# Rotary partners and head placement moved by SBUF-to-SBUF copies, low parts of rotated queries and keys computed on GpSimd

## The edit

The two products with cosine and sine are both made by VectorE from PSUM (the sine table has its signs exchanged), and the product with the sine is carried to the neighbouring partitions by two SBUF-to-SBUF transfers of 64 partitions. GpSimd adds the two, and later computes the low part as well, over 128 partitions in one operation. ScalarE makes a rotated unit's high part in one operation of 128 partitions. Since an operation of 128 partitions can't put each head where `q_stack` and `k_twice` want it, transfers do: four for each rotated query group, three for each key group (two before). The high part of a query lies in `xn` until then. The crossed keys get one ScalarE and one VectorE operation of 128 partitions in place of two of 64. The units Q and K of groups 0 to 3 change places in the slots, K now coming first, and the partners and the third norm are given a tile that shares memory with the context (`ct_spare`). The first key and query group of the first sequence keep the shuffle.

```diff
 UNITS = {
-    0: [("Q", 2, 0, LATE)],
-    1: [("V", 0, 0, LATE)],
-    2: [("K", 2, 0, LATE)],
+    0: [("V", 0, 0, LATE)],
+    1: [("K", 2, 0, LATE)],
+    2: [("Q", 2, 0, LATE)],
     3: [],
-    4: [("Q", 3, 0, LATE)],
-    5: [("V", 1, 0, LATE)],
-    6: [("K", 3, 0, LATE)],
+    4: [("V", 1, 0, LATE)],
+    5: [("K", 3, 0, LATE)],
+    6: [("Q", 3, 0, LATE)],
     7: [],
     8: [],
     9: [("V", 2, 0, LATE), ("L3", 0, -1, LATE)],
...
     25: [("Q", 7, 0, LATE)],
     26: [],
     27: [("V", 6, 0, LATE), ("L1", 0, 1, NOW)],
-    28: [("Q", 0, 1, LATE)],
-    29: [("K", 7, 0, LATE)],
-    30: [("K", 0, 1, LATE)],
-    31: [],
-    32: [("Q", 1, 1, NOW)],
-    33: [("V", 7, 0, LATE)],
-    34: [("K", 1, 1, LATE)],
+    28: [("K", 7, 0, LATE)],
+    29: [("K", 0, 1, LATE)],
+    30: [("Q", 0, 1, LATE)],
+    31: [("V", 7, 0, LATE)],
+    32: [],
+    33: [("K", 1, 1, LATE)],
+    34: [("Q", 1, 1, LATE)],
     35: [],
 }
 FLAT = [u for s in range(SLOTS) for u in UNITS[s]]
...
-BEHIND = {
-    "turn": {("Q", 0): 2, ("K", 0): 2, ("Q", 1): 2, ("K", 1): 2, ("Q", 2): 2, ("K", 2): 2, ("Q", 3): 2, ("K", 3): 2},
-    "split": {("Q", 0): 3, ("K", 0): 3, ("Q", 1): 3, ("K", 1): 3, ("Q", 2): 3, ("K", 2): 3, ("Q", 3): 3, ("K", 3): 3},
-    "low": {("Q", 0): 4, ("K", 0): 3, ("Q", 1): 3, ("K", 1): 4, ("Q", 2): 4, ("K", 2): 4, ("Q", 3): 4, ("K", 3): 3},
-}
+BEHIND = {"partners": 1, "sum": 2, "high": 3, "low": 4, "place": 4}
...
+        with nc.sbuf_tensor("ct_spare", [P, 2, NC, T], F32) as ct_spare:
+            pass
+        norm3, late_partners = ct_spare[:, 0, :, :], ct_spare[:, 1, :, :]
...
+        def queries_in(b, g):
+
+            if g >= NG:
+                return q_ready.sem, q_ready.at(b, 0, g - NG + 1)
+            return (q_ready.sem, 1) if b == g == 0 else q_placed_at(b, 0, g)
+
+        def query_before(b, off, g):
+
+            return q_placed_at(b, off, g - 1) if g else q_placed_at(b, off - 1, NG - 1)
+
+        def partners(kind, g):
+
+            return late_partners if kind == "K" and g else xn[:]
 
         ctx_ready = Signal("ctx_ready", 1)
...
+            def fetch_partners(b, kind, g, off):
+
+                n = order_of(kind, g)
+                if kind == "Q":
+                    sp.wait_ge(*query_before(b, off, g))
+                if (kind, g) == ("Q", 0) or kind == "K" and g > 1:
+                    sp.wait_ge(roped.sem, roped.at(b, off, 1 if kind == "Q" else n - 1))
+                if (kind, g) == ("K", 1):
+                    sp.wait_ge(k_projected.sem, k_projected.at(b, off - 1, 2 * NG))
+                    sp.wait_ge(v_projected.sem, v_projected.at(b, off - 1, 2 * NG))
+                sp.wait_ge(sin_done.sem, sin_done.at(b, off, n + 1))
+                there = partners(kind, g)
+                for odd in range(2):
+                    sp.dma_start(there[odd::2, :, :], swap[1 - odd::2, :, :]).then_inc(partners_in.sem, 16)
+
+            def spread_odd_head(b, g, off):
+
+                sp.wait_ge(k_hi_ready.sem, k_hi_ready.at(b, off, g + 1))
+                for rows in OWN:
+                    sp.dma_start(flat(k_twice[rows, g % 2, 1, :, :]).bitcast(F32),
+                                 flat(k_twice[HD:P, g % 2, 0, :, :]).bitcast(F32)).then_inc(k_doubled[g % 2].sem, 16)
+
+            def spread_even_head(b, g, off):
+
+                sp.wait_ge(k_doubled[g % 2].sem, k_doubled[g % 2].at(b, off, g // 2 + 1) - 16)
+                sp.wait_ge(*k_ready(b, off, g))
+                sp.dma_start(flat(k_twice[HD:P, g % 2, 0, :, :]).bitcast(F32),
+                             flat(k_twice[0:HD, g % 2, 0, :, :]).bitcast(F32)).then_inc(k_doubled[g % 2].sem, 16)
+
+            def place_queries(b, g, off):
+
+                before = g - 2 if g >= 2 else g + 2 * NG - 2
+                sp.wait_ge(scored.sem, scored.at(b, off if g >= 2 else off - 1, HG * before + HG))
+                sp.wait_ge(q_high.sem, q_high.at(b, off, g + 1))
+                for i, own in enumerate(OWN):
+                    sp.dma_start(flat(q_stack[own, g % 2, i, :, :]).bitcast(F32),
+                                 flat(xn[own, :, :])).then_inc(q_placed[g % 2].sem, 16)
+                sp.wait_ge(q_low.sem, q_low.at(b, off, g + 1))
+                for i, (own, other) in enumerate(zip(OWN, OTHER)):
+                    sp.dma_start(flat(q_stack[other, g % 2, i, :, :]).bitcast(F32),
+                                 flat(rope[own, 1, :, :])).then_inc(q_placed[g % 2].sem, 16)
+
             def body(b):
...
-                        pe.wait_ge(q_ready.sem, q_ready.at(b, 0, g + 1))
+                        pe.wait_ge(*queries_in(b, g))
...
 
-            def split(b, kind, g, off):
-
-                n = order_of(kind, g)
-                act.wait_ge(roped.sem, roped.at(b, off, n + 1))
-                high_part(b, flat(rope[:, n % 2, :, :]), kind, g, off)
+            def keys_high(b, src, g, off):
+
+                before = g - 2 if g >= 2 else g + 2 * NG - 2
+                act.wait_ge(scored.sem, scored.at(b, off if g >= 2 else off - 1, HG * before + HG))
+                nc.scalar.activation(flat(k_twice[:, g % 2, 0, :, :]), src, ACT.Copy).then_inc(k_hi_ready.sem, 1)
+
+            def rotated_high(b, kind, g, off):
+
+                act.wait_ge(roped.sem, roped.at(b, off, order_of(kind, g) + 1))
+                if kind == "K":
+                    keys_high(b, flat(rope[:, 0, :, :]), g, off)
+                    return
+                nc.scalar.activation(flat(xn[:]).bitcast(F32R), flat(rope[:, 1, :, :]), ACT.Copy).then_inc(q_high.sem, 1)
 
             def opening():
 
...
-                    for i, own in enumerate(OWN):
-                        dve.wait_ge(k_hi_ready.sem, k_hi_ready.at(b, off, 2 * g + i + 1))
-                        last = nc.vector.tensor_tensor(flat(k_lo[own, g % 2, :, :]), src[own, :],
-                                                       flat(k_twice[own, g % 2, i, :, :]).bitcast(F32), ALU.subtract)
-                    last.then_inc((k_rotated_ready if g < NG else k_crossed_ready).sem, 1)
-
-            def cosines(b, ps, kind, g, off):
+                    dve.wait_ge(k_hi_ready.sem, k_hi_ready.at(b, off, g + 1))
+                    nc.vector.tensor_tensor(flat(k_lo[:, g % 2, :, :]), src[:], flat(k_twice[:, g % 2, 0, :, :]).bitcast(F32),
+                                            ALU.subtract).then_inc(k_crossed_ready.sem, 1)
...
+            def rotate(b, ps, kind, g, off):
 
                 n = order_of(kind, g)
+                projected = q_projected if kind == "Q" else k_projected
+                dve.wait_ge(projected.sem, projected.at(b, off, g + 1))
+                if n:
+                    dve.wait_ge(partners_in.sem, partners_in.at(b, off, n))
+                else:
+                    dve.wait_ge(partners_in.sem, partners_in.at(b, off - 1, 2 * NG))
+                halves = ps.rearrange("p (c t) -> p c t", c=NC)
+                cos, sin = (table[:].unsqueeze(1).to_broadcast([P, NC, T]) for table in (cos_sb, sin_sb))
+                nc.vector.tensor_tensor(swap[:], halves, sin, ALU.mult).then_inc(sin_done.sem, 1)
                 if kind == "Q":
-                    dve.wait_ge(q_ready.sem, q_ready.at(b, off if g else off - 1, g if g else NG))
+                    dve.wait_ge(*query_before(b, off, g))
                 else:
                     dve.wait_ge(*k_ready(b, off if g else off - 1, (g - 1) % NG))
-                projected = q_projected if kind == "Q" else k_projected
-                dve.wait_ge(projected.sem, projected.at(b, off, g + 1))
-                if b + off == 0 and n == 0:
-                    dve.wait_ge(small_in, 32)
-                cos = cos_sb[:].unsqueeze(1).to_broadcast([P, NC, T])
-                nc.vector.tensor_tensor(rope[:, n % 2, :, :], ps.rearrange("p (c t) -> p c t", c=NC), cos,
-                                        ALU.mult).then_inc(cos_done.sem, 1)
-
-
-                dve.wait_ge(roped.sem, roped.at(b, off, n))
-                carry_wait()
-                nc.vector.stream_shuffle(flat(swap[:]), ps, [i ^ 1 for i in range(32)]).then_inc(swapped.sem, 1)
+                nc.vector.tensor_tensor(rope[:, int(kind == "Q"), :, :], halves, cos, ALU.mult).then_inc(cos_done.sem, 1)
...
-                    for kind, g, off in rotated(s, "low"):
-                        if exists(b, off) and not opens(b, kind, g):
-                            split(b, flat(rope[:, order_of(kind, g) % 2, :, :]), kind, g, off)
...
-            def turn(b, kind, g, off):
+            def rotated_sum(b, kind, g, off):
 
                 n = order_of(kind, g)
-                pool.wait_ge(swapped.sem, swapped.at(b, off, n + 1))
-                nc.gpsimd.tensor_tensor(swap[:], swap[:], sin_sb[:].unsqueeze(1).to_broadcast([P, NC, T]),
-                                        ALU.mult).then_inc(sin_done.sem, 1)
-                pool.wait_ge(sin_done.sem, sin_done.at(b, off, n + 1))
+                at = int(kind == "Q")
```

(72 more changed lines are left out.)

105 lines of the change are left out of this document (56 added, 49 removed).

## The program it belongs to

```python
# B=32, T=256, D=256; 16 heads of 64 dims; 8 experts of 256x256, top 2
def _rope(x, cos, sin):                    # pairs of neighbouring dims
    xe, xo = x[..., 0::2], x[..., 1::2]
    re = xe * cos - xo * sin
    ro = xe * sin + xo * cos
    return stack([re, ro], -1).reshape(x.shape)

h = layernorm(x)
q, k, v = heads(h @ Wq), heads(h @ Wk), heads(h @ Wv)
q, k = _rope(q, cos, sin), _rope(k, cos, sin)
x = x + merge(softmax(q @ k.T * 64**-0.5) @ v) @ Wo

h = layernorm(x)
q, (k, v) = heads(h @ cWq), heads(split(ctx @ Wkv))
s = q @ k.T * 64**-0.5 - (1 - mask)[query rows] * 1e6
x = x + merge(softmax(s) @ v) @ Wout + bout

h = layernorm(x)
gates = top2(softmax(h @ Wg)) / their sum
x = x + sum_e gates[e] * (h @ We[e] + be[e])
```

## Baseline

| what | value |
|---|---|
| time, median of 3 (lowest to highest) | 541.44 us (540.88 to 543.52) |
| profiled execution, slowest core | span 539.0 us, 10127 instructions |
| spans of the 8 cores | 535.7 to 539.0 us |
| TensorE busy | 473.4 us, 88% |
| VectorE busy | 403.8 us, 75% |
| ScalarE busy | 339.4 us, 63% |
| GpSimd busy | 243.6 us, 45% |
| chain that ended last | TensorE 39%, VectorE 33%, GpSimd 8%, ScalarE 7%, issue 11% |

### One profiled run, no edit

How to read it: one execution, slowest core, us unless ns; L and a number is a source line. 1 busy time by engine, 2 the same in 40 slices (tenths; PEclk the granted TensorE clock), 3 DMA queues, 4 the chain that set the end, 5 groups by cost and what they waited for, 6 DMA issues and landing times.

```text
span 539.0 us, 10127 instructions; the slowest of 8 cores (535.7 to 539.0 us)
## 1 busy us (share of the span) xinstructions
PE 473.4 (88%) x3422; PEld 395.7 (73%) x3422; DVE 403.8 (75%) x1058; ACT 339.4 (63%) x908; POOL 243.6 (45%) x225
## 2 busy tenths in 40 slices
PE   4668768699989899999999899999998899998887
PEld 4567647687878777778887677788887677787675
DVE  3899954577888984786779975786879965775347
ACT  3368675388868665378778664287776763487610
POOL 1277542143768743034677842044586731133300
PEclk9779897789989899999999999999999999999989
DMA  7672422010000010220001011110100101100000
GB/s 191 188 227 59 120 85 81 21 41 0 21 21 21 19 41 1 52 62 2 21 21 31 10 41 27 29 60 1 41 21 21 41 1 30 45 20 21 1 6 20
DMA packets 18451, 23.74 MB, mean 44 GB/s; under 512 B 3040, under 2 KB 11232, under 8 KB 18400
## 3 DMA queue, kind: packets, MB, share of 16 engines
q1 hardware_dynamic: 17984, 23.08, 16.5%
q10 hardware_dynamic: 416, 0.01, 0.0%
HBM read 13.65 MB, written 1.05 MB: 27 GB/s over the span
## 4 chain that ended last, share of the span: by engine, by line
PE 39%; DVE 33%; issue 11%; POOL 8%; ACT 7%; DMA 1%; SPq 0%; POOLq 0%; ACTq 0%; DVEq 0%
DVE q_stack L1160 6%; PE unit_ps L638 6%; DVE k_lo L1173 6%; PE wo_ps L860 5%; PE unit_ps L648 5%; PE oT_ps L834 5%; PE pT_ps L816 4%; DVE neg_max L1135 4%; PE unit_ps L626 3%; POOL probs L1464 3%; DVE probs L1145 3%; PE score_ps L797 3%; PE score_ps L801 2%; ACT probs L993 2%; DVE w_lo L1056 2%
## 5 line engine op out<-in xcount | busy, mean ns | idle before, releaser
L1464 POOL TENSOR_TENSOR probs<-probs,inv_sum 128x512 f32<-128x512 f32 x128 | 135.5, 1061 | 183.9 <-DVE inv_sum L1128 183.9
L816 PE MATMUL pT_ps<-ident,probs 128*128 128x128 f32 x512 | 80.4, 285 | 22.1 <-POOL probs L1464 22.1
L816 PEld LDWEIGHTS pT_ps<-ident,probs 128*128 128x128 f32 x512 | 57.5, 144 | 48.1 <-issue 47.1
L993 ACT ACTIVATE probs<-probs,neg_max 128x256 f32<-128x256 f32 x128 | 63.7, 500 | 35.3 <-DVE probs L1145 34.7
L981 ACT ACTIVATE pT<-pT_ps 128x512 f32<-128x512 f32 x128 | 75.6, 594 | 15.5 <-PE pT_ps L816 15.2
L993 ACT ACTIVATE probs<-score_ps,neg_max 128x256 f32<-128x256 f32 x128 | 59.6, 476 | 40.8 <-DVE neg_max L1135 37.6
L834 PE MATMUL oT_ps<-pT,v_sb 128*64 128x256 f32 x512 | 69.4, 392 | 2.3 <-ACT pT L981 2.3
L1145 DVE TENSOR_SCALAR_CACHE_REDUCE probs<-score_ps,mask_add 128x256 f32<-128x256 f32 x128 | 54.2, 480 | 15.7 <-PE score_ps L801 15.2
L797 PE MATMUL score_ps<-k_twice,q_stack 128*128 128x256 f32 x256 | 44.9, 296 | 13.8 <-DVE k_lo L1173 4.9
L638 PE MATMUL unit_ps<-xs_hi,w_lo 128*128 128x256 f32 x176 | 56.0, 318 | 0.0
L638 PE MATMUL unit_ps<-xs_lo,w_hi 128*128 128x256 f32 x176 | 52.4, 298 | 0.0
(11 more groups left out here) (198 smaller groups left out, 1225.0 us busy)
## 6 DMA issues: line engine op xcount, KB each, us to landing
k_twice<-k_twice SPq DMA_DIRECT2D x64, 128.0 KB, 2.2
landing<-dram_we SPq DMA_DIRECT2D x8, 256.0 KB, 3.3
landing<-dram_ckv SPq DMA_DIRECT2D x7, 256.0 KB, 6.7
landing<-dram_so SPq DMA_DIRECT2D x4, 256.0 KB, 7.2
landing<-dram_cq SPq DMA_DIRECT2D x4, 256.0 KB, 8.0
landing<-dram_co SPq DMA_DIRECT2D x4, 256.0 KB, 4.2
xn<-dram_ctx SPq DMA_DIRECT2D x4, 256.0 KB, 3.0
landing<-dram_sv SPq DMA_DIRECT2D x3, 256.0 KB, 7.1
```

The source lines that it names most:

```text
L816: last = nc.tensor.transpose(pT_ps[s % 2][:, k * T + t * P:k * T + (t + 1) * P], probs[:, hs % P_BUFS, t, k * P:(k + 1) * P], ident[:])
L993: last = nc.scalar.activation(dst, src, ACT.Exp, bias=neg_max[:, h % STATS, t:t + 1], scale=1.0 if h < H else -1.0, accum_out=row_sum[:, h ...
L1464: nc.gpsimd.tensor_tensor(weights, weights, inv.unsqueeze(2).to_broadcast([P, NT, T]), ALU.mult).then_inc(probs_ready.sem, 1)
```

## Forecast, written ahead of the run

The prediction took VectorE to bound the kernel in the self-attention slots, with TensorE taking over once it is relieved. Gains of 17 and 2 us against 7 us of new waits gave 541.4 - 19 + 7 = 529 us, range 514 to 543.

## Measured

Slower: a run takes 7.4% more time than it did.

The changed kernel takes 582.03 us (median of 4 runs, 580.13 to 583.43) against 541.92 us before (four runs; 541.44 above is the median of three of them): a ratio of 1.0744, 95% interval 1.0706 to 1.0783. It is 40 us slower. Executions in which one die showed a lower granted clock and took longer are left out of the medians and ratios here, which changes only one median given here by more than 0.1 us: 564.5 us for the kernel with the shuffle, 565.0 with such a run. The profiled execution has spans of 569.8 to 578.3 us over the cores (before 535.7 to 539.0) and a mean granted clock of 0.932 to 0.946 (before, the median of each die was 0.967).

What follows compares the result with a forecast made beforehand.

Steps and rivals of the forecast that it cites:

- VectorE bounds the self-attention slots: Self-attention slots: VectorE busy 28.9 of 30 us; TensorE's loss of 4.3 us in each of four sequences, 17 us, can be had.
- GpSimd is neutral: Rotated units on GpSimd: two operations before and after, a low part replacing the sine product, each near 1.49 us.
- The exchange is neutral: Partner exchange of rotated units: VectorE's 735 ns shuffle becomes a product of about the same length.
- The new waits: Partner exchanges and query placements in one in-order queue: VectorE and GpSimd stall now and then, costing 7 us.
- The opening: Start of the kernel, where VectorE also splits weights: may give 2 us more.
- The other side: Query placement too late in three of four groups: twelve 3 us VectorE waits, 36 us against 19, near 550; slower 0.14.

## Afterwards

### Why the prediction was wrong

The forecast was 529 us, 514 to 543, and 78% for faster; the kernel took 582.0 us, 40 us slower than before. The main cause is waiting for SBUF-to-SBUF transfers in SyncE's one in-order queue, at two places. ScalarE waits for the last query group's placement (the four transfers that bring its high and low parts into `q_stack`) before it may write the third norm's parts, which share memory with the rotation's tile: with tiles of their own, for which the low part of one weight matrix was left out, the kernel took 561.3 us, 20.8 less. And VectorE and GpSimd wait for the exchanged partners: with the exchange done by a VectorE shuffle and all else as changed it took 564.5 us, 17.5 less. With both it took 543.7 us, 38.3 less, so the two account for nearly all of the loss.

- **VectorE bounds the self-attention slots, and relieving it by the low parts gives 17 us, 4.3 per sequence.** Right as a mechanism, and too large. VectorE's work fell from 403.8 to 319.6 us, as the sum had it ("over 80 us"). In the kernel with both waits taken away, groups 0 to 3 of the third sequence took 37.8 us against 40.1 before: 2.3 us per sequence, where 4.3 had been taken. Of this 0.5 us went again around group 7, the last of the crossed ones (14.1 us against 12.2 ahead of it, then 12.1 against 13.4). The price of the low parts was also no price of their own: over all 8 cores of the kernel before, the 57 of 512 such operations that ran beside no GpSimd operation took 684 to 691 ns, the other 455 took 1345 ns on average. By my estimate from these, 64 of them are 44 us of work out of the 81.7 us in the page's rows, and the rest is what they lose beside GpSimd.
- **GpSimd is neutral, two operations per rotated unit as before.** Right for its load: 231.3 us of work against 243.6. The low parts took 1.29 us each with no wait before them. But GpSimd stood 61.3 us idle before the rotary sums, for transfers, and its sum, two low parts and two scalings of probabilities are 5.8 us of the loop that the next point describes. No run puts the low parts alone back on VectorE, so what they cost there stays open.
- **The exchange is neutral, as a product takes as long as a shuffle.** Right for VectorE's busy time (687 against 735 ns) and wrong for the time. The product's tile is single, so the next product must wait until the transfers have read it. The key's exchange was issued behind the previous query group's placement, which itself waited for GpSimd's low part. VectorE waited 50.2 us in 12 places for this, and the loop of exchange, sum, high part, low part, placement's issues and the next key's exchange came round in 13.6 and 14.8 us in the third sequence, whatever VectorE had to spare. A transfer took 2.0 to 2.4 us to land, as was assumed; what was not counted were the issues of about 0.5 to 0.6 us each, eleven for a key and a query group, and the waits inside the queue that hold back everything behind them.
- **The new waits, of VectorE and of GpSimd behind it, take off 7 us.** This is the step that failed. By the runs with each taken away they cost 38 us: the term was mis-sized more than fivefold. The waits were taken as stalls now and then, and not as a closed loop that every rotated group goes through, and ScalarE's wait at the third norm was not in the sum at all.
- **The opening may give 2 us more.** Wrong: the first sequence lost 12.9 us by the start of its last group. The first exchange stood behind weight loads in the queue, took 5.8 us from the end of its issue to landing, and VectorE waited 8.8 us; with the shuffle alone, the step from the first to the second group of heads fell from 24.6 to 19.0 us (15.7 before).
- **The other side, as it was put:** placements that come too late, three a sequence, 3 us each on VectorE, near 550 us. Its own terms give 558 (541.4 - 19 + 36). The right object, but the wrong wait: the costliest was ScalarE's, through memory that the third norm shares, once a sequence. It was 6.2 us in the third sequence, and TensorE's granted clock was 0.77 in the 15 us around it, so part of that stretch ran at 1.2 GHz. In the kernel before, ScalarE waited there for the last key's low part by VectorE, and it cost 3.0 us in all. The change moved the last query group from slot 4 to slot 6, which puts its low part from slot 8 to slot 10, and put two transfers behind it. With the slots as changed and queries put back to ScalarE and VectorE, VectorE's wait behind ScalarE there fell from 17.6 to 2.4 us, so it is not the slots alone. The forecast did not follow who else waits for that group.

The Trainium skill, in "DMA: Bandwidth & Descriptors", section "Anatomy of one DMA — SWDGE (gpsimd) path", puts the fixed part of a transfer that GpSimd issues at about 2.0 us. The transfers here are issued by SyncE, and the trace has medians of 2.0 to 2.4 us to landing for them. The same section says that any semaphore wait happens on the issuing sequencer before dispatch. The trace agrees: SyncE's queue stood 29.0 us waiting for landings of key copies and 27.2 us for GpSimd's low parts of keys, with all later issues behind it.

How far reordering the queue can help is open. Issuing the key's exchange ahead of the query's placement, with no other edit, made the kernel slower, 601.8 us: the next query's exchange and its cosine product both need the placement landed, and that then came later. With queries put back to ScalarE and VectorE and no placement transfers the kernel took 559.5 us. What the key half of the change costs or gives by itself stays open; with the query half and the exchange both put back it took 552.9 us, but in another order of VectorE's work. No run puts the units back into their old slots either.

The kernel with both waits gone is still behind in the first sequence: its last group of heads starts at 153.4 us, against 143.6 before and 156.5 in the changed kernel; the later sequences win about 8 us of that back. Most of the first sequence's 12.9 us goes with the placement transfers: with the query half put back the group starts at 148.1 us, and with the exchange put back too at 145.3.

### What to carry to other kernels

Moving work from a busy engine into transfers trades busy time for latency: count the whole loop from a buffer's writing to its being free again (issue, place in the queue, landing, the reader), and compare it with the time between two uses, before counting any gain. List every wait on a tile's last reader, also those of other stages that share its memory, and look in which slot the new last reader ends. A queue that waits for semaphores is an engine with a static order: what stands first in it delays all behind it. And before work is moved off a busy engine, look whether its operations take as long when the other engines are quiet: part of the price may lie in what runs beside them.

### What was not expected of the hardware

- An issue of a 128 KB SBUF-to-SBUF transfer held SyncE's queue for 0.46 to 0.60 us in the median, by place, and for 2.0 us once. A query group's four issues took about 2.4 us, as long as one landing.
- With the DMA engines 57 to 82% busy in the opening with weight loads, a partner exchange took 5.8 us from the end of its issue to landing, against a median of 2.0 us.
- VectorE's low parts of rotated units, with two inputs from SBUF, took 684 to 691 ns in the kernel before where no GpSimd operation ran beside them, and 1345 ns on average where one did.
- VectorE's products of the third norm took 1188 ns on average, against 565 ns for the same norm before:

```profile
L1170 DVE TENSOR_SCALAR ct_spare<-x,mean_var,rstd 128x256 f32<-128x256 f32 x6 | 6.9, 1188 | 2.5 <-POOL rstd L1513 2.5
...
L1086 DVE TENSOR_SCALAR xn<-x,mean_var,rstd 128x256 f32<-128x256 f32 x6 | 3.2, 565 | 0.0
```

In the second sequence two of them took 2.3 us from 190.0 us on, with one GpSimd operation under way from 189.8 us and one from 190.8 us. Over all 8 cores of both kernels, no such norm product took more than 417 ns unless GpSimd was scaling probabilities or making a low part. Before, 24 of them ran beside a scaling and took 0.7 us; in the changed kernel 48 ran beside a key's low part, half of them beside a scaling too, and took 1.0 to 1.4 us. So VectorE's norm products cost more where the low parts on GpSimd fall beside them. The Trainium skill, in "GPSIMD Engine Reference", section "Specifications", says that GpSimd shares its SBUF interfaces with VectorE, with contention for VectorE instructions that run in a two-port mode or have two SBUF inputs. The times of the low parts, with their two SBUF inputs, agree. Those of the norm products, with one such tensor, would fit the two-port case; no trace shows in which mode they ran.
